# Loads of the images and stores of the output issued by SyncE, with new orders of steps and PSUM banks, in a hybrid of convolutional attention, windowed attention and a quantised layer

### What is the reference?

```python
x = conv_attn(x)          # group norm; q, k, v = 1x1 conv; softmax(q^T k / sqrt(C)) over 1024 tokens; proj; + x
t = to_tokens(x)
t = t + attn(ln(t))       # 8 heads of 16 in windows of 32 tokens; layer norm; relu FFN of 512; layer norm
t = t + ffn(ln(t))        # clip and round to float8 e4m3, one 128 x 128 matrix, bias
x = from_tokens(t)
```

### What was edited?

The functions `load_x` and `store` are now SyncE's: SyncE waits for the same events, and issues the same transfers from its own queue. ScalarE's `ffn` step ends with the copy into `o_sb`. All five lists of steps are new, and with them the banks. No instruction that computes is added, removed or resized.

```diff
 PROGRAM = {
     "pe": """
-        vg:1@2- max:2@5- k:1@4-- max:3@3- pv0:0@2-- max:4@5- max:5@3- max:6@4- pv1:0-- max:7@5- max:8@3- q:1@4--
-        shift:0@5- out:0@2-- turn_x:0@3- max:9@5- st:0@0- st:1@1- max:10@4- pv:0- score0:1@2-- score1:1@5-- st:2@0-
-        pv:1- turn_mid:0@3-- st:3@1- max:11@2- max:12@5- v:1@4-- up0:0@3-- up1:0@2-- up2:0@4-- up3:0@3-- st:4@0-
-        turn_x:1@4- down:0@3-- pv0:1@4-- pv1:1-- st:5@1- pv:2- out:1@2-- pv:3- max:13@5- st:6@0- max:14@2- pv:4-
-        st:7@1- max:15@4- pv:5- pv:6- turn_mid:1@5-- shift:1@3- pv:7- up0:1@3-- up1:1@4-- up2:1@5-- up3:1@2--
-        st:8@0- gn1:0@5 down:1@2-- pv:8- st:9@1- turn_in:0@3- st:10@0- pv:9- gn2:0@3 k:0@2- st:11@1- v:0@4- pv:10-
-        st:12@0- q:0@4- pv:11- st:13@1- pv:12- pv:13- st:14@0- st:15@1- turn_q:0@2-- score0:0@5- score1:0@4- pv:14-
-        pv:15- ffn:0@2-- kg:0@4 qg:0@3 turn_q:1@2-- qg:1@5 ffn:1@2-- vg:0@2 max:0@4 kg:1@3 turn_in:1@4- max:1@5""",
+        turn_in:1@4-- max:2@3- qg:1@2- max:3@5- max:4@3- k:1@4-- pv0:0@5-- max:5@2- max:6@3- pv1:0-- max:7@2-
+        q:1@4-- v:1@3-- shift:0@2- out:0@5-- vg:1@3- turn_x:0@2- max:8@5- st:0@0- st:1@1- max:9@4- score0:1@3--
+        score1:1@2-- pv:0- st:2@0- turn_mid:0@5-- pv:1- max:10@3- st:3@1- up0:0@2-- up1:0@4-- up2:0@5-- up3:0@2--
+        st:4@0- max:11@5- max:12@3- down:0@4-- pv0:1@2-- pv1:1-- pv:2- st:5@1- out:1@5-- st:6@0- pv:3- max:13@4-
+        max:14@5- pv:4- pv:5- max:15@3- st:7@1- pv:6- turn_mid:1@3-- shift:1@2- pv:7- turn_x:1@4- up0:1@2--
+        up1:1@5-- up2:1@3-- up3:1@4-- st:8@0- down:1@4-- st:9@1- st:10@0- pv:8- turn_in:0@5- k:0@3- turn_q:0@4--
+        pv:9- st:11@1- pv:10- st:12@0- gn1:0@2 q:0@5- st:13@1- pv:11- gn2:0@3 ffn:0@2-- pv:12- st:14@0- st:15@1-
+        score0:0@5- score1:0@3- pv:13- pv:14- pv:15- kg:0@4 kg:1@3 v:0@2- turn_q:1@5-- qg:0@4 vg:0@5 max:0@4
+        ffn:1@2-- max:1@5""",
     "dve": """
-        ln_in:1-- kg:0- qg:0- turn_p0:0-- prob1:0-- max:0- qg:1- turn_p1:0-- max:1- turn_in:1-- kg:1- max:2- max:3-
...
+        kg:1- max:0- turn_p1:0-- max:1- max:2- turn_in:1-- max:3- qg:1- max:4- k:1-- max:5- max:6- max:7- maxima:0-
...
+        score0:0- score1:0- prob0:0- pv:15- kg:0 ln_in:1- turn_p0:0- prob1:0- qg:0""",
     "act": """
...
-        turn_q:0-- st:15- score0:0- score1:0- ffn:0-- kg:0 turn_q:1-- qg:0 qg:1 ffn:1-- norm_in:1- kg:1 vg:0
-        turn_in:1- bias_x:0 vg:1""",
...
+        seed:15- quant:1-- gn2:0 st:14- st:15- ffn:0-- score0:0- score1:0- kg:0 kg:1 turn_q:1-- v:0- qg:0 bias_x:0
+        vg:0 norm_in:1- ffn:1-- turn_in:1- qg:1 k:1- pv1:0- q:1- v:1- shift:0 seed:0 seed:1 vg:1 st:0 turn_x:0
+        seed:2 st:1""",
...
     "sp": """
-        k:1-- place0:1-- place1:1-- k:0- place0:0- place1:0-""",
+        place0:1- place1:1- load_x:0+ store:1-- k:0 place0:0 place1:0 k:1 store:0-""",
 }
...
+            def load_x(kind, img, _):
+
+                if due(value := upto(img - 1, 2, per=2)):
+                    sp.wait_ge(s["turn_x_mm"], value)
+                if due(value := upto(img - 1)):
+                    sp.wait_ge(s["h_hi"], value)
+                if due(value := upto(img - 1)):
+                    sp.wait_ge(s["h32_made"], value)
+                sp.dma_start(x_sb[:, :], a["x"][img]).then_inc(s["x_in"], 16)
+
+            def store(kind, img, h):
+                sp.wait_ge(s["o_made"], upto(2 * img + h))
+                sp.dma_start(out[img, :, HALF * h:HALF * (h + 1)], o_sb[:, h, :]).then_inc(s[f"stored{h}"], 16)
...
-            def load_x(kind, img, _):
...
-                act.dma_start(x_sb[:, :], a["x"][img]).then_inc(s["x_in"], 16)
...
                 sc.activation(o_sb[:, h, :], bank("ffn", h), ACT.Identity, bias=col(BFB)).then_inc(s["o_made"], 1)
-                act.wait_ge(s["o_made"], upto(n))
-                act.dma_start(out[img, :, HALF * h:HALF * (h + 1)], o_sb[:, h, :]).then_inc(s[f"stored{h}"], 16)
```

More of the change, by code:

```diff
@@ L54 @@
-        st:8@0- gn1:0@5 down:1@2-- pv:8- st:9@1- turn_in:0@3- st:10@0- pv:9- gn2:0@3 k:0@2- st:11@1- v:0@4- pv:10-
-        st:12@0- q:0@4- pv:11- st:13@1- pv:12- pv:13- st:14@0- st:15@1- turn_q:0@2-- score0:0@5- score1:0@4- pv:14-
-        pv:15- ffn:0@2-- kg:0@4 qg:0@3 turn_q:1@2-- qg:1@5 ffn:1@2-- vg:0@2 max:0@4 kg:1@3 turn_in:1@4- max:1@5""",
-    "dve": """
-        ln_in:1-- kg:0- qg:0- turn_p0:0-- prob1:0-- max:0- qg:1- turn_p1:0-- max:1- turn_in:1-- kg:1- max:2- max:3-
[L59 to L62, removed]
@@ L63 @@
-    "act": """
[L64 to L68, removed]
-        turn_q:0-- st:15- score0:0- score1:0- ffn:0-- kg:0 turn_q:1-- qg:0 qg:1 ffn:1-- norm_in:1- kg:1 vg:0
-        turn_in:1- bias_x:0 vg:1""",
+        turn_in:1@4-- max:2@3- qg:1@2- max:3@5- max:4@3- k:1@4-- pv0:0@5-- max:5@2- max:6@3- pv1:0-- max:7@2-
@@ new lines @@
+        pv:9- st:11@1- pv:10- st:12@0- gn1:0@2 q:0@5- st:13@1- pv:11- gn2:0@3 ffn:0@2-- pv:12- st:14@0- st:15@1-
+        score0:0@5- score1:0@3- pv:13- pv:14- pv:15- kg:0@4 kg:1@3 v:0@2- turn_q:1@5-- qg:0@4 vg:0@5 max:0@4
+        ffn:1@2-- max:1@5""",
+    "dve": """
+        kg:1- max:0- turn_p1:0-- max:1- max:2- turn_in:1-- max:3- qg:1- max:4- k:1-- max:5- max:6- max:7- maxima:0-
+        pv1:0-- q:1-- out:0-- max:8- max:9- score0:1-- score1:1-- prob0:1-- turn_mid:0-- prob1:1-- turn_p0:1--
+        max:10- turn_p1:1-- max:11- down:0-- pv1:1-- out:1-- max:12- max:13- max:14- max:15- maxima:1- turn_mid:1--
+        ln_q:0-- pv:7- ln_in:0- quant:0-- down:1-- turn_in:0- gn0:0 k:0- ln_q:1-- gn1:0 q:0- gn2:0 quant:1--
+        score0:0- score1:0- prob0:0- pv:15- kg:0 ln_in:1- turn_p0:0- prob1:0- qg:0""",
@@ new lines @@
+    "act": """
+        norm_mid:0-- score0:1-- seed:3- turn_mid:0-- score1:1-- st:2- seed:4- up0:0-- up1:0-- up2:0-- up3:0-- st:3-
+        seed:5- pv1:1-- st:4- seed:6- st:5- st:6- norm_out:0-- seed:7- norm_mid:1-- st:7- turn_mid:1-- shift:1-
+        seed:8- turn_x:1- up0:1-- up1:1-- up2:1-- up3:1-- quant:0-- st:8- seed:9- seed:10- norm_in:0- st:9-
+        turn_in:0- seed:11- norm_out:1-- k:0- st:10- seed:12- st:11- turn_q:0-- seed:13- st:12- seed:14- q:0- st:13-
+        seed:15- quant:1-- gn2:0 st:14- st:15- ffn:0-- score0:0- score1:0- kg:0 kg:1 turn_q:1-- v:0- qg:0 bias_x:0
+        vg:0 norm_in:1- ffn:1-- turn_in:1- qg:1 k:1- pv1:0- q:1- v:1- shift:0 seed:0 seed:1 vg:1 st:0 turn_x:0
+        seed:2 st:1""",
@@ L71 @@
     "pool": """
-        prob1:0-- bias_out:1-- keep:0-- out:0-- prob0:1-- prob1:1-- norm_mid:0-- keep:1-- down:0-- out:1--
-        norm_out:0-- norm_mid:1-- ln_q:0-- ln_in:0- quant:0-- down:1-- bias_out:0- norm_out:1-- ln_q:1-- gn2:0
-        quant:1-- prob0:0- ln_in:1-""",
+        prob0:0-- keep:0-- ln_in:1-- prob1:0-- bias_out:0-- out:0-- bias_out:1-- prob0:1-- prob1:1-- norm_mid:0--
+        down:0-- keep:1-- out:1-- norm_out:0-- norm_mid:1-- ln_q:0-- ln_in:0- quant:0-- down:1-- norm_out:1--
@@ L75 @@
+        ln_q:1-- gn2:0 quant:1--""",
     "sp": """
-        k:1-- place0:1-- place1:1-- k:0- place0:0- place1:0-""",
+        place0:1- place1:1- load_x:0+ store:1-- k:0 place0:0 place1:0 k:1 store:0-""",
 }
@@ L344, in place_probs @@
                 return step
-            run(sp, "sp", {"k": place_keys, "place0": place_probs(0), "place1": place_probs(1)}, prologue)
+            def load_x(kind, img, _):
[9 more added lines that the diff above has]
+                sp.dma_start(out[img, :, HALF * h:HALF * (h + 1)], o_sb[:, h, :]).then_inc(s[f"stored{h}"], 16)
+            run(sp, "sp", {"load_x": load_x, "store": store, "k": place_keys, "place0": place_probs(0), "place1": place_probs(1)}, prologue)
             for h in range(2):
@@ L609, in ffn @@
                 sc.activation(o_sb[:, h, :], bank("ffn", h), ACT.Identity, bias=col(BFB)).then_inc(s["o_made"], 1)
-                act.wait_ge(s["o_made"], upto(n))
-                act.dma_start(out[img, :, HALF * h:HALF * (h + 1)], o_sb[:, h, :]).then_inc(s[f"stored{h}"], 16)
             run(act, "act", {"norm_in": normalise(y, t, 0), "norm_mid": normalise(y, y, 1), "norm_out": normalise(w, w, 2),
-                      "quant": normalise(z, u, 3), "load_x": load_x, "gn2": gn2, "bias_x": bias_x, "turn_x": turn_x, "qg": global_hi("qg", qgh, QGB), "kg": global_hi("kg", kgh, KGB), "vg": vg, "shift": make_shift, "seed": seed, "st": st,
+                      "quant": normalise(z, u, 3), "gn2": gn2, "bias_x": bias_x, "turn_x": turn_x, "qg": global_hi("qg", qgh, QGB), "kg": global_hi("kg", kgh, KGB), "vg": vg, "shift": make_shift, "seed": seed, "st": st,
                       "turn_in": turned_hi("turn_in", "x_hi"), "q": q, "k": k, "v": v, "score0": score(0),
```

### What did one profiled run look like?

One profiled execution on the slowest core, in us unless ns is written; L12 is line 12 of the kernel. 1 busy time (PEld: TensorE's weight loads), 2 busy tenths in 40 slices (PEclk: granted clock), 3 DMA queues, 4 the chain that ended last, 5 costly groups with the idle time before them and its releaser, 6 DMA issues. The chain is left out here.

```text
span 2314.5 us, 59631 instructions
## 1 busy us (share of the span) xinstructions
PE 2141.3 (93%) x21394; PEld 1563.5 (68%) x21394; DVE 1698.6 (73%) x5284; ACT 1736.7 (75%) x3393; POOL 1272.5 (55%) x1576
## 2 busy tenths in 40 slices
PE   4899999999999999999999999999999999999984
PEld 2667666677766677766677766677766667766663
DVE  6677777777787777777777777777787777787753
ACT  2678777878777878777877777878777878777863
POOL 5256555566555566555556555556555556555554
PEclk8999999999999999999999999999999999999997
DMA  1111111111111111111111111111111111111110
GB/s 45 23 43 32 38 44 46 29 42 29 39 43 46 30 42 29 39 43 46 31 42 29 39 42 46 31 42 32 37 42 46 33 40 33 36 41 46 35 31 19
DMA packets 76188, 86.84 MB, mean 38 GB/s; under 512 B 20624, under 2 KB 55440, under 8 KB 76048
## 3 DMA queue, kind: packets, MB, share of 16 engines
q1 hardware_dynamic: 62368, 52.44, 9.4%
q10 hardware_dynamic: 13680, 33.04, 4.3%
HBM read 18.29 MB, written 16.78 MB: 15 GB/s over the span
## 5 line engine op out<-in xcount | busy, mean ns | idle before, releaser
L993 PEld LDWEIGHTS ps<-vg,p 128*128 128x128 f32 x4096 | 511.5, 192 | 51.9 <-issue 12.9
L993 PE MATMUL ps<-vg,p 128*128 128x129 f32 x4096 | 537.9, 278 | 0.7 <-ACT p L544 0.7
L392 POOL TENSOR_SCALAR nmean<-mv 128x4 f32<-128x4 f32 x256 | 58.3, 228 | 575.3 <-DVE mv L763 572.0
L544 ACT ACTIVATE p<-ps 128x512 f32<-128x512 f32 x512 | 300.2, 587 | 91.1 <-PE ps L887 90.6
L725 DVE TENSOR_REDUCE cm<-ps 128x1 f32<-128x512 f32 x512 | 334.0, 679 | 15.5 <-PE ps L949 13.9
L537 ACT ACTIVATE ps<-shift 128x512 f32<-128x512 f32 x512 | 300.9, 596 | 17.4 <-ACT p L544 0.7
L428 POOL TENSOR_TENSOR e<-e,srec 128x512 f32<-128x512 f32 x128 | 134.0, 1047 | 241.5 <-DVE srec L808 241.5
L394 POOL TENSOR_TENSOR rstd<-veps,halfpow 128x4 f32<-128x4 f32 x256 | 265.8, 1038 | 0.0
L1089 PE MATMUL ps<-w,hid 128*128 128x128 f32 x2048 | 242.2, 277 | 5.2 <-ACT hid L596 2.0
L1089 PEld LDWEIGHTS ps<-w,hid 128*128 128x128 f32 x2048 | 233.5, 192 | 8.6 <-ACT hid L596 8.6
L587 ACT ACTIVATE oh<-ps 128x512 f16<-128x512 f32 x64 | 38.2, 597 | 240.2 <-PE ps L1057 240.2
(11 more groups left out here) (180 smaller groups left out, 5501.3 us busy)
## 6 DMA issues: line engine op xcount, KB each, us to landing
ptbd<-et SPq DMA_DIRECT2D x512, 64.0 KB, 2.0
kbd<-kk SPq DMA_DIRECT2D x512, 32.0 KB, 2.0
out_y<-o_sb ACTq DMA_DIRECT2D x64, 256.0 KB, 2.0
x_sb<-in_x ACTq DMA_DIRECT2D x31, 512.0 KB, 4.0
x_sb<-in_x SPq DMA_DIRECT2D x1, 512.0 KB, 3.5
e<-in_w_t SPq DMA_DIRECT2D x1, 256.0 KB, 3.6
w<-in_w_t SPq DMA_DIRECT2D x1, 256.0 KB, 3.6
hid<-in_in_w_t SPq DMA_DIRECT2D x1, 192.0 KB, 2.5
```

What stands on the lines that cost most here:

```text
L544: sc.activation(p32[:, c % PRING, :], bank("st", c), ACT.Exp, scale=C ** -0.5).then_inc(s["p_made"], 1)
L993: last = mm(ps[:, b, at:at + PVW], p32[:, c % PRING, part], vg32[:, j, :], start=j == 0 and q % 2 == 0, stop=j == MT - 1, skip_group_check ...
```

### How fast was the old version?

| | before |
|---|---|
| time, median of 3 runs | 2314.04 us (2309.74 to 2316.64) |
| time of the profiled execution | 2316.24 us |
| span of the profile | 2314.5 us |
| PE (TensorE) busy | 2141.3 us, 93% |
| ACT (ScalarE) busy | 1736.7 us, 75% |
| DVE (VectorE) busy | 1698.6 us, 73% |
| POOL (GpSimd) busy | 1272.5 us, 55% |
| mean granted TensorE clock | 0.986 of full speed |

### What did the forecast say?

The prediction took TensorE to bound the kernel (matmuls cover 67.98 of 71.0 us). From 2314 us it took 29 off for waits at the seam, added 28 for new waits and took 9 off elsewhere: 2304 us, between 2276 and 2332.

### Did it help?

Run time stayed within half a per cent, down by 0.42%.

The changed kernel takes 2302.77 us (2301.37 to 2304.88, 5 runs) beside 2315.55 us (2309.74 to 2316.64, 5 runs) of the kernel before: ratio 0.9958, 95% interval 0.9945 to 0.9971, so 0.42% faster. Its profiled execution took 2302.55 us, with a span of 2300.8 us.

A forecast was written before the change was run, and what follows sets the result against it.

The forecast's parts named there:

- such a gap: On ScalarE at `kgh`, behind the copy: 0.42 us idle from the store, counted only as help for TensorE's waits.
- The two waits at the seam of an image: TensorE's waits for the copy into `o_sb` (22.6 us) and behind `vg` (6.4 us): both go, -29 us.
- The new wait of `max:0` for the bank of `qg:0`: TensorE at `max:0`, only `vg:0` between: exposed wait for evictions `qgh` and `qgl`, 0.6 us an image.
- A longer wait at `turn_in:1`: TensorE waits for `norm_in:1`, now behind `bias_x` and `vg:0` on ScalarE: 15.2 us may grow by 0.3 us an image.
- Elsewhere: Small waits for transposes, probabilities and quantised values get shorter by the new spacing: 0.3 us an image, -9 us.
- filling and draining: Start and end of the kernel, 31 us idle in the first 58: stay as they are.

### Why was the prediction near: terms that missed in both directions?

The forecast was 2304 us and the kernel took 2302.8, but most of its terms do not hold one by one, and the sum came out by luck.

- **The main cause of the 0.42%: ScalarE no longer stops to issue transfers.** With the loads and stores alone moved to SyncE, in the old orders, the kernel took 0.9968 of its time (0.9958 to 0.9977); with the new orders and banks alone, 0.9993 (0.9982 to 1.0003); with both, 0.9958. In the old orders ScalarE stood 0.49 us between the second copy into `o_sb` and the layer norm `norm_in:1`, while it waited for its own copy and issued the store, and TensorE waited 0.52 us an image at `turn_in:1` for that norm. With the transfers alone moved that wait is gone, and an image takes 68.90 instead of 69.31 us. In the new orders the same store delayed the copy of the turned input, and by it `k:1`: without the store `k:1` starts 0.22 us sooner in the median image. Loads and stores were not moved apart; the gaps seen stand behind stores. The prediction saw such a gap (0.42 us ahead of `kgh`, behind the first store) and gave it no term of its own, because ScalarE has slack (it was 75% busy). That was the failed step: behind the second store of each image TensorE was waiting for ScalarE.
- **The two waits at the seam of an image, where `ffn:1` and `vg` follow each other, were to go (22.6 us behind the copy into `o_sb`, 6.4 us behind that of `vg`): right.** Neither is left in the list of waits. They went with the orders: with the transfers alone moved, 22.6 and 6.2 us stay.
- **The new wait of `max:0` for the bank of `qg:0`: right mechanism, three times too small.** 0.6 us an image was forecast, 1.95 measured (56.8 us from 200 to 2196 us). The term counted the copy `qgh` and the subtraction `qgl`; it left out that VectorE stood at its transposes and sums of probabilities when `qgh` was ready (in an image near the middle, until 1192.36 us, with `qgh` ready at 1191.27).
- **A longer wait at `turn_in:1`: hidden.** The forecast let it grow by 0.3 us an image; behind the longer wait at `max:0` it does not show. With `qgl` one step earlier on VectorE, 0.8 us of that wait moved to `turn_in:1`, so its input was not ready before either.
- **"Elsewhere" was small by forecast (0.3 us an image to win), and large in both directions by trace.** The forecast took TensorE's busy time (67.98 of 71.0 us) as matmuls that the change leaves as they are. It held short waits that hide in the records of pipelined matmuls: busy time fell 37 us with the same matmuls, and short waits away from the steps named above shrank by about 2.15 us an image. Against that, `k:0` right behind `turn_in:0` brought a wait of 1.5 us that the prediction missed, although two conversions (`xh`, then `xl`) stand between the steps.
- **A cost that it did not have: the clock.** TensorE's granted clock falls to half for 3.4 us behind the long wait in about every fifth image. The median image takes 68.71 us, the mean 68.98: the difference of 0.27 us an image is about 8 us over 31 images. With that wait split in two by taking `qgl` one step earlier, no such stretch is left between 200 and 2180 us, and the kernel took 0.9931 of the kernel before.

An estimate of the luck, from how much later TensorE's matmuls start than they would unhindered, times 31 images: the two waits at the seam gave -42 us (forecast -29), `max:0` +66 (forecast +19), `turn_in:1` -20 (forecast +9), everything else -67 and `k:0` +52 (forecast for both together -9). Errors of tens of us cancel to a sum of about -11, where -10 was forecast. The forecast also left filling and draining unchanged; the two profiled spans differ by 5.0 us outside of the 26 images in the middle, where six images at 0.33 us would give 2.0. In one profiled execution of each, that outer part is 0.6 us shorter than before with the transfers alone moved, and 6.9 us with the orders alone, so it goes with the orders; over ten runs the orders alone win at most 0.18%.

Why do the new orders win so little by themselves? What they took from many places (3.67 us an image) stands in two others (3.79 us, at `max:0` and `k:0`), and those waits are not held by the step that shows them. Moving `k:0` away from its wait of 1.5 us shortened the median image by 0.14 us; moving 0.9 us of matmuls, with two smaller moves, into the gap in front of `max:0` shortened the mean by 0.14 us; in both, waits came back at later steps. The chain of waits of the changed kernel shows what may lie under that, in an image near the middle (start, duration, what):

```profile
1241.17 0.45 PE ps L1008 x4
...
1249.64 0.50 ACT p L549
...
1250.76 0.37 ACT z L512
...
1251.79 0.81 DVE h L716
...
1262.25 0.57 DVE qgl L722
...
1265.87 0.61 DVE xl L778
...
1266.62 0.38 PE ps L888
```

From `turn_in:0` at 1241.17 to `k:1` at 1266.62 us, 25 us, the chain holds no matmul at all: about ten of ScalarE, then fifteen of VectorE, the latter nearly without a break. If that stretch sets the pace, a wait of TensorE in it can be moved, but not removed, while the work in ScalarE's and VectorE's order stays. This is argued from the chain, not shown. It fits the four moves of steps that were tried (`k:0` later; then also ScalarE's exponential ahead of a layer norm, which made the kernel slower than before, 1.0015; `qgl` earlier; matmuls into the gap): none shortened that work, and none won more than 0.14 us of the changed kernel's median image. Of what three of these kernels won beyond that, the traces put a part on the clock and a part on the first and last images. That a shorter run of VectorE's steps would win the time back was not tried, and stays open.

### What carries over to other kernels?

An engine that is 75% busy on average still has places where the bottleneck waits for it: a transfer that it issues behind its own result costs there, so ask at each issue who waits for the instruction behind it. When a new order trades many short waits for few long ones, look in the chain for a stretch without the bottleneck engine before moving steps: here four moves of steps around such a stretch of 25 us won at most 0.14 us of a median image of 68.7. And do not take a busy share of matmuls as a floor; compare the starts of matmuls.

### What did the runs show of the hardware?

The granted clock fell behind waits that were short: with TensorE waiting about 1.95 us at `max:0`, the matmuls of 512 columns soon behind it took 0.63 us instead of 0.39, at 1.2 instead of 2.4 GHz (granted clock 0.50), for 3.4 us, though TensorE was busy 67.20 of 71.00 us around it. TensorE's timeline of the changed kernel, rows of `max:0` and `max:1`:

```profile
1192.99 0.39 PE L952 MATMUL ps<-kgh,qgh 128*128 128x512 f16 x1 [1.95 <-DVE qgl L722]
...
1194.30 0.63 PE L952 MATMUL ps<-kgh,qgh 128*128 128x512 f16 x1
```

All four kernels with a wait of that length there (the changed one, the one with ScalarE issuing, and the two with `k:0` later) show such stretches from 200 to 2190 us (six, nine, six and eleven); the four without it (the kernel before, the one with the transfers alone moved, and the two with `qgl` earlier) show none. The Trainium skill (TensorE: Matmul & The Clock Gate, Part 1) has the same two levels and says that the gate follows how busy TensorE has been. The trace shows both levels, and a fall behind a stretch in which TensorE was busy 3.03 of 5.00 us; but the same wait stands in every image and the clock fell in about every fifth, and what sets these apart is not shown.

The loads took 3.8 us to land in the changed kernel (issued by SyncE) and 4.0 in the kernel before (ScalarE), the stores 2.5 and 2.0. With the old orders and SyncE issuing they took 3.5 and 2.0, with the new orders and ScalarE 3.3 and 2.2, so the issuing engine decides neither. The Trainium skill says that transfers issued from several engines share the same DMA engines, and that spreading the issue only saves the sequencer's time (Trainium Kernel Development and Optimization, Key Constraints). These times agree: the transfers as a whole became no faster, and what was won is ScalarE's time.
